# Five order tables and their PSUM places arranged anew in a ViT-tower kernel

### What is the reference?

```python
x = einsum("bchpwq,dcpq->bhwd", patches, conv_w) + conv_b          # 8x8 patches, D = 128
for i in range(2):                                                 # linear attention, 8 heads of 64
    q, k, v = split(ln(x) @ qkv_w[i])
    q = softmax(q, axis=-1) * scale                                # over features
    k = softmax(k, axis=-2)                                        # over tokens
    ctx = einsum("bhnd,bhne->bhde", k, v)
    x = x + einsum("bhnd,bhde->bhne", q, ctx) @ out_w[i] + out_b[i]
    x = x + gelu(ln(x) @ ff1_w[i] + ff1_b[i]) @ ff2_w[i] + ff2_b[i]
h = ln(x) @ head_w + head_b                                        # 192 features
h = h + softmax_attention(layernorm(h))                            # "a1": 12 heads of 16
z = layernorm(h)
e = gelu(ln(z) @ r_in_w.T + ...)                                   # "a2": router r1, rg, r2, r3, r4
bits = argmax of logits                                            # two bits a token
hh = z + bits[0] * softmax_attention(ln(z))                        # 12 heads of 16
out = hh + bits[1] * (gelu(ln(hh) @ fc1) @ fc2)
out = out + low-rank up(down(out)) chosen by the bits
h = h + out
```

### What was edited?

The tables of TensorE, ScalarE, VectorE and GpSimd list the same parts in another order, and TensorE's parts get other PSUM banks, from which the waits for former occupants follow by program. The fifth table, SyncE's, keeps its text. No instruction is added or dropped by hand; ScalarE's table loads follow from its order. The diff is long; here are ScalarE's table whole and the parts of TensorE's where the attentions run.

```diff
 PE_TEXT = """
...
-at.pv:0:2@3 a1.xT:2@1 at.s:1:2@2 a1.o:0@4 at.s:1:3@6 at.qk:2@0 at.pv:1:0@4 at.s:1:4@4 at.v:2@3 a2.zT:0@0 ln2T:7@3
-at.s:1:5@6 at.qk:3@0 ff1:7@2 ff2:7@4 at.s:2:0@2 at.s:2:1@0 at.pv:1:1@6 at.pv:1:2@4 at.s:2:2@4 at.s:2:3@2 a1.o:1@6
...
-at.qk:6@6 at.s:4:5@0 a2.m:1:0@4 a2.cT:0@6 a2.m:1:1@4 a2.m:1:2@2 a2.m:1:3@0 at.pv:4:0@7 at.pv:4:1@6 at.pv:4:2@5
-a2.m:1:4@0 a2.m:1:5@2 a2.rg:2@4 a1.o:3@7 a2.nT:0@4 a2.r3:0@2 a2.mT:1@3 a2.m:2:0@6 a2.r2:1@2 a2.m:2:1@0 at.v:6@2
...
+at.s:1:1@4 at.pv:0:2@1 at.s:1:2@2 at.s:1:3@6 a1.o:0@0 ln2T:7@1 a1.xT:2@5 at.qk:2@4 at.v:2@6 at.s:1:4@2 at.s:1:5@0
+a2.zT:0@4 at.pv:1:0@5 ff1:7@6 a2.r1:0@3 at.pv:1:1@2 at.qk:3@0 ff2:7@2 at.s:2:0@4 at.pv:1:2@6 at.s:2:1@6 at.s:2:2@2
...
+at.pv:4:0@6 a2.m:1:0@0 a2.r1:2@6 a2.m:1:1@0 a2.m:1:2@2 a2.m:1:3@4 a2.r2:0@7 at.v:6@1 a2.r3:0@0 a2.m:1:4@6 a2.m:1:5@2
+at.pv:4:1@5 at.pv:4:2@4 a2.cT:0@6 a2.r2:1@0 a2.r4:0@3 a2.mT:1@5 a1.o:3@4 a2.r3:1@5 a2.m:2:0@2 at.s:5:0@6 a2.m:2:1@0
...
 ACT_TEXT = """
-conv:0 ln1T:0 wq:0 ln1T:1 k:0 k:1 q:0 q:1 wf:0 v:0 kT:0 conv:1 kT:1 v:1 qT:0 qT:1 ln1T:2 ln1T:3 wq:1 k:2 v:2 wf:1 q:2
-ln2T:0 kT:2 ff1:0 k:3 q:3 qT:2 ln2T:1 ln1T:4 kT:3 v:3 ff1:1 k:4 ln2T:2 v:4 ff1:2 ln1T:5 qT:3 kT:4 q:4 k:5 v:5 ln1T:6
-kT:5 qT:4 q:5 k:6 ln2T:3 v:6 qT:5 q:6 ln2T:4 ff1:3 ff1:4 wide:0 ln2T:5 kT:6 ff1:5 ln1T:7 lnfT:0 qT:6 lnfT:1 a1.xT:0
-k:7 at.qk:0 wide:1 v:7 ln2T:6 kT:7 a1.xT:1 q:7 ff1:6 at.qk:1 at.s:0:0 at.s:0:1 at.s:0:2 at.s:0:3 qT:7 lnfT:2 at.s:0:4
-at.s:0:5 at.s:1:0 a1.xT:2 at.s:1:1 at.s:1:2 at.qk:2 at.s:1:3 wide:2 a2.zT:0 at.s:1:4 ln2T:7 at.s:1:5 ff1:7 at.qk:3
-at.s:2:0 at.s:2:1 at.s:2:2 at.s:2:3 lnfT:3 at.s:2:4 at.s:2:5 a2.r1:0 a1.xT:3 at.qk:4 a2.zT:1 at.s:3:0 at.s:3:1 a2.r1:1
-at.s:3:2 at.s:3:3 at.s:3:4 at.s:3:5 at.qk:5 a2.zT:2 a2.r2:0 a2.r1:2 at.s:4:0 at.s:4:1 at.s:4:2 at.s:4:3 at.qk:6
-at.s:4:4 at.s:4:5 a2.r3:0 a2.r2:1 a2.nT:0 at.s:5:0 at.s:5:1 a2.zT:3 at.s:5:2 at.s:5:3 a2.r1:3 at.qk:7 a2.r2:2 a2.r3:1
-at.s:5:4 at.s:5:5 at.s:6:0 at.s:6:1 at.s:6:2 at.s:6:3 at.s:6:4 at.s:6:5 hT:0 fc1:0:0 fc1:0:1 a2.r3:2 a2.nT:1 a2.nT:2
-a2.r2:3 at.s:7:0 at.s:7:1 at.s:7:2 at.s:7:3 at.s:7:4 at.s:7:5 a2.r3:3 outT:0 hT:1 fc1:1:0 hT:2 a2.nT:3 fc1:1:1 selT:0
-fc1:2:0 outT:1 hT:3 fc1:2:1 fc1:3:0 fc1:3:1 outT:2 outT:3 selT:1 selT:2 selT:3
+conv:0 wq:0 ln1T:0 ln1T:1 k:0 q:0 wf:0 conv:1 kT:0 q:1 v:0 k:1 v:1 kT:1 ln1T:2 qT:0 wide:0 ln1T:3 k:2 wq:1 qT:1 wf:1
+ln2T:0 q:2 v:2 v:3 kT:2 k:3 ff1:0 kT:3 qT:2 ln2T:1 q:3 ln1T:4 ff1:1 k:4 v:4 qT:3 kT:4 ln2T:2 ln1T:5 q:4 ff1:2 k:5 q:5
+qT:4 kT:5 ln2T:3 v:5 ln1T:6 qT:5 k:6 q:6 ln2T:4 ff1:3 v:6 ff1:4 kT:6 ln2T:5 ff1:5 ln1T:7 lnfT:0 qT:6 v:7 lnfT:1
+a1.xT:0 k:7 at.qk:0 wide:1 kT:7 ln2T:6 q:7 a1.xT:1 ff1:6 at.qk:1 qT:7 at.s:0:0 at.s:0:1 at.s:0:2 at.s:0:3 at.s:0:4
+lnfT:2 at.s:0:5 at.s:1:0 at.s:1:1 a1.xT:2 at.s:1:2 at.s:1:3 at.qk:2 ln2T:7 wide:2 at.s:1:4 a2.zT:0 at.s:1:5 ff1:7
+a2.r1:0 at.qk:3 at.s:2:0 at.s:2:1 lnfT:3 at.s:2:2 at.s:2:3 at.s:2:4 at.s:2:5 a1.xT:3 at.qk:4 at.s:3:0 a2.zT:1 at.s:3:1
+at.s:3:2 at.s:3:3 a2.r1:1 at.s:3:4 at.qk:5 at.s:3:5 at.s:4:0 a2.zT:2 at.s:4:1 at.s:4:2 at.s:4:3 at.s:4:4 at.qk:6
+at.s:4:5 a2.r1:2 a2.r2:0 a2.r3:0 a2.r2:1 a2.r3:1 at.s:5:0 at.s:5:1 at.s:5:2 at.s:5:3 a2.r2:2 a2.zT:3 a2.nT:0 a2.r1:3
+at.qk:7 at.s:5:4 at.s:5:5 at.s:6:0 at.s:6:1 at.s:6:2 at.s:6:3 at.s:6:4 at.s:6:5 a2.r2:3 hT:0 a2.r3:2 fc1:0:0 fc1:0:1
+a2.nT:1 a2.r3:3 a2.nT:2 at.s:7:0 hT:1 at.s:7:1 at.s:7:2 outT:0 fc1:1:0 at.s:7:3 at.s:7:4 at.s:7:5 fc1:1:1 hT:2 fc1:2:0
+a2.nT:3 fc1:2:1 outT:1 selT:0 hT:3 fc1:3:0 fc1:3:1 selT:1 outT:2 outT:3 selT:2 selT:3
 """
...
```

More of the change, by code:

```diff
@@ L104 @@
-at.qk:6@6 at.s:4:5@0 a2.m:1:0@4 a2.cT:0@6 a2.m:1:1@4 a2.m:1:2@2 a2.m:1:3@0 at.pv:4:0@7 at.pv:4:1@6 at.pv:4:2@5
-a2.m:1:4@0 a2.m:1:5@2 a2.rg:2@4 a1.o:3@7 a2.nT:0@4 a2.r3:0@2 a2.mT:1@3 a2.m:2:0@6 a2.r2:1@2 a2.m:2:1@0 at.v:6@2
-at.s:5:0@6 at.s:5:1@0 a2.m:2:2@4 a2.m:2:3@6 a2.zT:3@3 at.s:5:2@0 at.pv:5:0@2 at.s:5:3@4 a2.r1:3@7 a2.m:2:4@0
-a2.m:2:5@2 at.qk:7@4 a2.mT:2@6 a2.r4:0@0 a2.r3:1@7 a2.r2:2@1 at.pv:5:1@6 at.s:5:4@2 a2.o:0@0 at.s:5:5@6 at.s:6:0@2
-at.s:6:1@0 at.v:7@5 at.s:6:2@6 a2.r4:1@3 at.pv:5:2@4 at.s:6:3@0 at.s:6:4@2 at.s:6:5@6 a2.cT:1@4 at.pv:6:0@0
@@ L109 @@
[L109 to L113, removed]
@@ L114 @@
-up:1@6 selT:3@1 up:2@2 up:3@4
+conv:0:0@2 conv:0:1 conv:0:2 conv:0:3 embed:0@0 embed:1@5 conv:1:0@3 ln1T:0@0 ln1T:1@2 conv:1:1 q:0@6 k:0@0 conv:1:2
+q:1@4 conv:1:3 kT:0@6 k:1@2 embed:2@7 v:0@0 embed:3@6 v:1@4 ctx:0@1 ln1T:2@6 kT:1@2 qT:0@0 ctxw:0@4 ctx:1@6 k:2@2
+ln1T:3@5 ctxw:1@1 att:0@0 q:2@4 qT:1@0 v:2@2 ln2T:0@6 v:3@0 kT:2@6 k:3@4 att:1@3 ctx:2@7 ff1:0@0 q:3@6 ctxw:2@3
+ff2:0@4 kT:3@2 ln2T:1@5 qT:2@0 ctx:3@7 att:2@6 ln1T:4@4 ff1:1@0 ctxw:3@3 k:4@4 ff2:1@7 v:4@0 qT:3@6 kT:4@4 ln2T:2@0
+q:4@2 ln1T:5@4 att:3@5 ff1:2@0 k:5@6 q:5@4 ctx:4@0 ff2:2@1 qT:4@6 kT:5@2 ln2T:3@1 v:5@4 ctxw:4@2 ctx:5@5 ln1T:6@6
@@ new lines @@
+att:4@0 qT:5@2 k:6@4 q:6@6 v:6@2 ln2T:4@1 ctxw:5@4 ff1:3@6 att:5@4 ff1:4@0 kT:6@6 ff2:3@2 ln2T:5@5 ff2:4@0 ctx:6@1
+ff1:5@4 ctxw:6@3 lnfT:0@0 ln1T:7@1 qT:6@6 ff2:5@4 head:0@3 v:7@0 att:6@2 k:7@4 lnfT:1@3 a1.xT:0@0 q:7@6 head:1@2
+at.qk:0@0 ln2T:6@7 kT:7@4 at.v:0@0 a1.xT:1@3 ctx:7@1 ff1:6@6 at.qk:1@2 ff2:6@4 qT:7@6 at.s:0:0@4 at.s:0:1@6 at.s:0:2@2
+at.v:1@0 at.s:0:3@4 ctxw:7@1 at.s:0:4@6 lnfT:2@0 att:7@1 at.s:0:5@4 at.s:1:0@2 at.pv:0:0@6 head:2@7 at.pv:0:1@0
+at.s:1:1@4 at.pv:0:2@1 at.s:1:2@2 at.s:1:3@6 a1.o:0@0 ln2T:7@1 a1.xT:2@5 at.qk:2@4 at.v:2@6 at.s:1:4@2 at.s:1:5@0
@@ new lines @@
+a2.zT:0@4 at.pv:1:0@5 ff1:7@6 a2.r1:0@3 at.pv:1:1@2 at.qk:3@0 ff2:7@2 at.s:2:0@4 at.pv:1:2@6 at.s:2:1@6 at.s:2:2@2
+a1.o:1@1 lnfT:3@5 at.s:2:3@4 at.s:2:4@0 at.v:3@7 at.s:2:5@2 head:3@6 at.pv:2:0@4 a2.m:0:0@6 a2.m:0:1@2 a2.m:0:2@0
+a2.m:0:3@6 at.pv:2:1@5 at.pv:2:2@4 a2.m:0:4@0 a2.m:0:5@6 a1.xT:3@2 at.qk:4@2 a2.mT:0@5 at.v:4@7 a1.o:2@5 at.s:3:0@6
+at.s:3:1@0 a2.zT:1@2 at.s:3:2@4 a2.rg:0@6 a2.r1:1@7 at.s:3:3@0 at.pv:3:0@3 at.qk:5@4 at.s:3:4@0 at.s:3:5@2 at.s:4:0@6
+at.v:5@1 a2.zT:2@0 at.s:4:1@4 a2.rg:1@2 at.pv:3:1@1 at.s:4:2@6 at.s:4:3@2 at.pv:3:2@1 at.s:4:4@0 at.qk:6@4 at.s:4:5@2
@@ new lines @@
+at.pv:4:0@6 a2.m:1:0@0 a2.r1:2@6 a2.m:1:1@0 a2.m:1:2@2 a2.m:1:3@4 a2.r2:0@7 at.v:6@1 a2.r3:0@0 a2.m:1:4@6 a2.m:1:5@2
+at.pv:4:1@5 at.pv:4:2@4 a2.cT:0@6 a2.r2:1@0 a2.r4:0@3 a2.mT:1@5 a1.o:3@4 a2.r3:1@5 a2.m:2:0@2 at.s:5:0@6 a2.m:2:1@0
+at.s:5:1@2 at.s:5:2@4 a2.m:2:2@6 a2.r2:2@1 at.s:5:3@2 a2.rg:2@0 a2.m:2:3@4 at.pv:5:0@0 at.pv:5:1@3 a2.zT:3@2 a2.nT:0@0
+a2.m:2:4@6 a2.m:2:5@4 a2.r1:3@1 at.qk:7@2 a2.mT:2@1 a2.r4:1@1 at.s:5:4@6 a2.rg:3@5 at.v:7@0 at.s:5:5@4 at.s:6:0@2
+at.s:6:1@6 a2.o:0@0 at.s:6:2@2 at.s:6:3@4 at.pv:5:2@1 at.pv:6:0@6 at.s:6:4@2 at.s:6:5@0 a2.r2:3@4 a2.cT:1@6 a2.r3:2@3
@@ new lines @@
+hT:0@5 at.pv:6:1@1 at.pv:6:2@2 a2.m:3:0@6 a2.m:3:1@0 a2.m:3:2@4 fc1:0:0@2 a2.m:3:3@6 a2.m:3:4@0 fc1:0:1@4 a2.r4:2@3
+a2.m:3:5@0 a2.nT:1@2 a2.cT:2@6 a2.r3:3@5 a2.o:1@0 a2.nT:2@1 a2.mT:3@6 fc2:0@5 hT:1@3 a2.r4:3@4 at.s:7:0@6 a2.o:2@2
+at.s:7:1@4 at.s:7:2@0 outT:0@6 fc1:1:0@2 at.pv:7:0@1 at.s:7:3@6 at.s:7:4@4 at.s:7:5@2 fc1:1:1@0 at.pv:7:1@6
+at.pv:7:2@3 down:0@5 hT:2@0 fc2:1@4 a2.cT:3@0 fc1:2:0@6 a2.nT:3@3 fc1:2:1@0 a2.o:3@6 selT:0@2 outT:1@0 fc2:2@5 hT:3@1
+down:1@0 fc1:3:0@4 fc1:3:1@2 selT:1@6 up:0@4 fc2:3@0 outT:2@5 up:1@4 outT:3@2 down:2@0 down:3@2 selT:2@7 selT:3@4
@@ L115 @@
+up:2@1 up:3@7
 """
 ACT_TEXT = """
-conv:0 ln1T:0 wq:0 ln1T:1 k:0 k:1 q:0 q:1 wf:0 v:0 kT:0 conv:1 kT:1 v:1 qT:0 qT:1 ln1T:2 ln1T:3 wq:1 k:2 v:2 wf:1 q:2
-ln2T:0 kT:2 ff1:0 k:3 q:3 qT:2 ln2T:1 ln1T:4 kT:3 v:3 ff1:1 k:4 ln2T:2 v:4 ff1:2 ln1T:5 qT:3 kT:4 q:4 k:5 v:5 ln1T:6
-kT:5 qT:4 q:5 k:6 ln2T:3 v:6 qT:5 q:6 ln2T:4 ff1:3 ff1:4 wide:0 ln2T:5 kT:6 ff1:5 ln1T:7 lnfT:0 qT:6 lnfT:1 a1.xT:0
-k:7 at.qk:0 wide:1 v:7 ln2T:6 kT:7 a1.xT:1 q:7 ff1:6 at.qk:1 at.s:0:0 at.s:0:1 at.s:0:2 at.s:0:3 qT:7 lnfT:2 at.s:0:4
@@ L129 @@
+at.qk:7 at.s:5:4 at.s:5:5 at.s:6:0 at.s:6:1 at.s:6:2 at.s:6:3 at.s:6:4 at.s:6:5 a2.r2:3 hT:0 a2.r3:2 fc1:0:0 fc1:0:1
+a2.nT:1 a2.r3:3 a2.nT:2 at.s:7:0 hT:1 at.s:7:1 at.s:7:2 outT:0 fc1:1:0 at.s:7:3 at.s:7:4 at.s:7:5 fc1:1:1 hT:2 fc1:2:0
+a2.nT:3 fc1:2:1 outT:1 selT:0 hT:3 fc1:3:0 fc1:3:1 selT:1 outT:2 outT:3 selT:2 selT:3
 """
 DVE_TEXT = """
-embed:0 embed:1 n1:0 n1:1 wq:0 k:0 q:0 k:1 q:1 qsum:0 qsum:1 ctx:0 embed:2 embed:3 n1:2 wf:0 n1:3 ctxw:0 ln1T:2 ln1T:3
-att:0 k:2 n2:0 ctx:1 q:2 k:3 qsum:2 ctxw:1 q:3 att:1 ctx:2 n2:1 ff2:0 qsum:3 n1:4 ctxw:2 wq:1 att:2 ctx:3 k:4 n2:2
@@ L134 @@
[L134 to L148, removed]
+embed:0 embed:1 n1:0 n1:1 wq:0 q:0 k:0 qsum:0 wf:0 q:1 k:1 embed:2 embed:3 n1:2 ctx:0 ln1T:2 n1:3 ctxw:0 ctx:1 qsum:1
@@ new lines @@
+ln1T:3 k:2 ctxw:1 att:0 n2:0 q:2 qsum:2 k:3 att:1 ctx:2 wq:1 wf:1 n2:1 ctxw:2 q:3 ff2:0 ctx:3 n1:4 qsum:3 att:2 ctxw:3
+k:4 ff2:1 n2:2 ln2T:2 n1:5 q:4 att:3 qsum:4 n2:3 k:5 q:5 ff2:2 ctx:4 ln2T:3 n1:6 qsum:5 ctxw:4 ctx:5 ln1T:6 att:4 k:6
+n2:4 q:6 ctxw:5 att:5 qsum:6 n2:5 ff2:3 ff2:4 ctx:6 n1:7 nf:0 ctxw:6 ln1T:7 ff2:5 head:0 nf:1 an:0 att:6 k:7 q:7 n2:6
+head:1 at.qk:0 ln2T:6 an:1 at.v:0 qsum:7 ctx:7 ff2:6 at.qk:1 at.s:0:0 at.s:0:1 at.s:0:2 at.v:1 at.s:0:3 nf:2 ctxw:7
```

(20 more changed lines are left out.)

### Where does the old version spend its time?

The page is one execution under the profiler, slowest core; times in us unless marked ns, Lnnn a source line. Parts: engine busy times, 40 slices in busy tenths (PEclk is TensorE's granted clock), DMA queues, the critical chain, the costliest instruction groups (busy, mean ns, idle before and its releaser), DMA issues.

```text
span 375.5 us, 6970 instructions
## 1 busy us (share of the span) xinstructions
PE 335.9 (89%) x2488; PEld 266.9 (71%) x2488; DVE 240.2 (64%) x585; ACT 223.7 (60%) x500; POOL 92.1 (25%) x161
## 2 busy tenths in 40 slices
PE   7989999999999978879887579987879999999996
PEld 5437588988888966766565447855556778699996
DVE  0036679866795777679975895785997593724122
ACT  1033658976858628797694944988256844853212
POOL 0023422743562673312321010300010000302020
PEclk9999999999999999989989997997899999999999
DMA  7999430000000000331032701440400400000002
GB/s 252 406 422 337 125 113 2 2 2 0 2 3 0 3 2 16 110 99 31 1 103 66 210 4 26 105 119 10 127 4 5 127 2 3 2 2 0 2 0 84
DMA packets 10892, 27.47 MB, mean 73 GB/s; under 512 B 2260, under 2 KB 4172, under 8 KB 10348
## 3 DMA queue, kind: packets, MB, share of 16 engines
q1 hardware_dynamic: 9564, 25.05, 21.2%
q10 hardware_dynamic: 1296, 1.99, 1.5%
HBM read 16.69 MB, written 0.79 MB: 47 GB/s over the span
## 4 chain that ended last, share of the span: by engine, by line
PE 55%; DVE 15%; ACT 11%; issue 7%; DMA 6%; SPq 3%; POOL 2%; ACTq 0%; DVEq 0%
PE psum L1053 9%; PE psum L1070 6%; PE psum L1332 6%; DMA room<-im 5%; PE psum L1079 5%; DVE smax L907 5%; PE psum L1340 4%; PE psum L1091 4%; ACT room L700 3%; PE psum L1270 3%; PE psum L1110 3%; PE psum L1062 3%; PE psum L1189 2%; SPq L443 2%; PE psum L1163 2%
## 5 line engine op out<-in xcount | busy, mean ns | idle before, releaser
L907 DVE TENSOR_REDUCE smax<-psum 128x4 f32<-128x1024 f32 x48 | 57.2, 1215 | 8.4 <-PE psum L1091 8.3
L1053 PE MATMUL psum<-parts 128*128 128x256 f32 (+1 forms) x288 | 51.7, 328 | 2.2 <-POOL parts L477 0.8
L466 POOL TENSOR_TENSOR vareps<-moments,epsilon 128x2 f32<-128x2 f32 x36 | 7.5, 208 | 188.4 <-DVE moments L768 188.2
L1053 PEld LDWEIGHTS psum<-parts 128*128 128x128 f32 x288 | 41.2, 189 | 7.8 <-issue 2.5
L700 ACT ACTIVATE room<-psum,smax 128x256 f32<-128x256 f32 x96 | 44.1, 505 | 1.5 <-DVE smax L907 1.5
L1091 PE MATMUL psum<-parts 64*128 64x256 f32 x288 | 32.1, 320 | 13.1 <-ACT room L700 7.2
L1091 PEld LDWEIGHTS psum<-parts 64*128 64x128 f32 x288 | 21.9, 190 | 26.8 <-issue 25.5
L1110 PE MATMUL psum<-room 128*128 128x512 f32 x64 | 29.0, 600 | 1.8 <-DMA room<-im 1.8
L1070 PE MATMUL psum<-room,a_w 96*128 96x256 f32 x96 | 28.8, 462 | 1.9 <-ACT room L670 1.3
L1070 PEld LDWEIGHTS psum<-room,a_w 96*128 96x128 f32 x96 | 21.6, 232 | 7.1 <-ACT room L670 1.8
L469 POOL TENSOR_TENSOR rstd<-vareps,minushalf 128x2 f32<-128x2 f32 x36 | 25.4, 705 | 2.8
(11 more groups left out here) (160 smaller groups left out, 692.6 us busy)
## 6 DMA issues: line engine op xcount, KB each, us to landing
parts<-parts SPq DMA_DIRECT2D x96, 96.0 KB, 2.3
room<-im SPq DMA_DIRECT2D x8, 512.0 KB, 9.2
room<-im SPq DMA_DIRECT2D x4, 1024.0 KB, 21.3
room<-wl SPq DMA_DIRECT2D x2, 768.0 KB, 11.4
lw<-wl SPq DMA_DIRECT2D x4, 256.0 KB, 17.6
a_w<-w_a SPq DMA_DIRECT2D x2, 432.0 KB, 18.3
out<-os SPq DMA_DIRECT2D x4, 192.0 KB, 1.9
rowp<-rows ACTq DMA_DIRECT2D x1, 578.0 KB, 17.4
```

The lines of the kernel that those rows point to most:

```text
L907: nc.vector.tensor_reduce(smax[:, q, u % 2, 4 * (u // 2):4 * (u // 2) + 4].rearrange("p (x r) -> p r x", x=2), slot(part, k).rearrange("p ...
L1053: last = mm(out_, stationary(x), moving(y), start=(n == 0), stop=(n == 2))
```

### What were the times without the change?

| | before |
|---|---|
| time, median of 3 runs | 376.16 us (376.01 to 379.33) |
| profiled execution: its time, its span | 377.28 us, 375.5 us |
| PE busy | 335.9 us (89%), 2488 matmuls |
| PEld busy (weight loads) | 266.9 us (71%) |
| DVE busy | 240.2 us (64%) |
| ACT busy | 223.7 us (60%) |
| POOL busy | 92.1 us (25%) |
| mean granted TensorE clock | 0.971 |

### What happened to the run time?

Run time went up by 1.6%.

The changed order is slower: a median of 383.24 us (379.45 to 384.95) beside 378.61 us (376.01 to 380.30) before, a ratio of 1.0162 with a 95% interval of 1.0115 to 1.0210 (six executions each; the ratio and its interval come from fast executions alone, so it is not the quotient of the two medians). The prediction was 372 us, between 364 and 380.

A forecast was written before the change was run, and what follows sets the result against it. TensorE was taken to set the pace where fed, with room only in its waits from 195 to 285 us. The terms 3.2 + 2.6 - 1 - 0.5 gave about 4.3 us, so 372 us, between 364 and 380.

The forecast's parts named there:

- The step on the clock: 195 to 285 us: fewer gaps save part of the slow clock; one group of twelve matmuls kept fast gives 2.6 us.
- The step on table loads: ScalarE, second to sixth attention: four loads of 1.28 us go, 3.2 us gained; two added at the last attention, 1 us charged.
- the early part: Early, wide:0 on ScalarE and the scaling on GpSimd come into a stretch that was full; 0.5 us charged.
- The rival to the other side: 45 to 95 us or after 285 us: waits of about 1 us before some eight pieces, near 381 us; slower by over 1%: 0.21.

### Why was the prediction wrong?

**The main cause.** The changed order is slower because TensorE spends more time at 1.2 GHz in the attention stage: 34 to 49 us in its six executions, median 42 us, where the order before spends 15 to 41 us in 25, median 22 us. In the profiled execution of the changed order all of it lies between 161 and 285 us. Executions of one kernel at different clocks price this at 0.32 to 0.39 us for each us at half rate, so the 20 us between the medians come to 6.5 to 8 us. Measured were 4.6 us between the medians of the comparison, 6.3 us against the median of those 25 executions (376.9 us), and 1.6% by the ratio, about 6 us. At equal clock the two orders lie within about 1 us (383.2 to 384.0 us at 0.945, beside 383.9 to 384.3 us at 0.946 before). When spare matmuls, whose results nobody reads, were put into TensorE's waits (62 in the changed order, 54 in the order before) and every order was kept, the clock rose to between 0.977 and 1.000, the changed order fell from 383.2 to 373.3 us, and the order before from 377.4 to 373.4 us. With the clock at 1.000 the same 2488 matmuls of the kernel were busy for about 326 us in the changed order (340.4 us without the spare ones) and about 327 us in the order before (335.9 us). That experiment shows the clock as the cause and not a sign of longer waits. Its limit: the changed kernel without spare matmuls was not run again beside it, only the kernel before, which took 377.4 us there and 376.9 us beside the earlier runs.

The Trainium skill, page "TensorE: Matmul & The Clock Gate", section "Part 1: The HAM clock gate", says that the clock has two levels, set by how busy TensorE has lately been, and that the number of slow matmuls of one kernel differs from run to run. The traces agree: 0.89 in the attention stage with waits of up to 2.3 us, 1.00 with spare matmuls ahead of 12 of the parts that waited; and from 0.936 to 0.955 over executions of the changed kernel.

**The step on the clock had the wrong sign.** Of the gain of 4.3 us that the prediction forecast, 2.6 us were to come from the clock: it took fewer waits as a faster clock, with one group of twelve matmuls kept at full rate. That group came out at 4.51 us instead of 5.49 us, where a fast one takes 2.86 us, and two such groups were slow in both kernels (5.49 and 4.54 us before, 4.51 and 4.33 us after). TensorE's idle time did shrink, from 39.6 to 37.4 us, but the time at half rate grew from 21.8 to 34.0 us in the profiled executions. Idle time from 140 to 290 us was equal, 25.4 us before and 25.2 us after, and the clock there went from 0.93 to 0.89. From 195 to 285 us TensorE was idle 13.4 us instead of 16.8 us, and even there the clock fell, from 0.89 and 0.93 (up to and from 230 us) to 0.85 and 0.88. A sum of idle time does not tell the clock.

**The step on table loads was counted rightly, and no gain from it is seen at the end.** A table load is ScalarE's switch between Exp and Gelu. Four loads of 1.28 us were to leave the stretch from 195 to 285 us and two to come behind it; the trace has 7 loads instead of 11 there and 6 instead of 4 behind. The prediction took two to three of the four as lying on the path, 3.2 us, and charged 1 us for the two. TensorE's idle time from 195 to 285 us did shrink by 3.4 us, but from 140 to 195 us it grew by 3.2 us (8.6 us before, 11.8 us after). With the clock held by spare matmuls the changed order took 371.4 to 372.5 us (clock 1.000) beside 372.1 and 373.2 us for the order before (0.999 and 1.000), and the early part alone gives about 1 us of that. As far as these few executions tell, hardly anything is left for the loads; no run took them apart from the rest of the late part.

**The early part gained instead of costing.** The prediction held that no order could gain much where TensorE is over 95% busy, and charged 0.5 us to the early part. The changed order had done 3.1 us more work by 140 us (132.9 us busy instead of 129.8). Only 0.7 us of it came in the full stretch from 45 to 95 us, so that sentence held; 0.8 us came from 20 to 45 us and 1.8 us from 95 to 140 us, where TensorE had been about 91% busy. With the early part alone (up to about 134 us) in front of the old order the kernel took 375.65 us, a ratio of 1.000 (0.995 to 1.005), about 1 us less than the kernel before at equal clock. The late part alone behind the old beginning took 384.24 us, a ratio of 1.019 (1.010 to 1.028): the whole loss stands there.

**The rival to the other side was the wrong one.** It named new waits of about 1 us in the stretches where TensorE had never starved, with 381 us. The stretch from 45 to 95 us got busier (48.7 us instead of 48.0), and from 285 to 320 us it stayed at 34.3 us. The time was near 381 us for another reason, the clock, which that sentence named only as an addition.

**What stays open.** Which feature of the new order calls the clock down more often is not settled; order and PSUM banks were always changed together. In the changed kernel the clock mostly fell behind waits of 1.2 to 2.3 us, for instance at 192 us behind one of 2.28 us, but at 226 us behind waits of 0.72 us and less; and the kernel before kept its full clock from 208 to 220 us behind waits of 2.09 and 1.32 us. The size of a wait alone does not tell it.
